# One scan instruction for both column blocks of a unit in a Mamba and mixture-of-experts layer

## The diff under test

A unit's two scans become one instruction over 512 columns. The first decay of each block is set to zero once and the activations fill columns 1 to 255, so that the second block starts afresh. In chunks that continue a sequence, the first decay (head, by ScalarE for 16 state indices at a time) is multiplied with the carried states once in a half chunk, and a small instruction per unit (`lead`) adds the result to the first product column of both blocks. Products are now formed two units ahead of the scan instead of one, behind the unit's scan and pieces, in the same two buffers.

```diff
             def exps(w):
-                at_least(act, s_scan, 2 * (w - EXP_SLOTS) + 2)
+                at_least(act, s_scan, w - EXP_SLOTS + 1)
...
-                    nc.scalar.activation(aexp[:, w % EXP_SLOTS, i, :], delta[:, c % 2, e, :], ACT.Exp,
+                    nc.scalar.activation(aexp[:, w % EXP_SLOTS, i, 1:CH], delta[:, c % 2, e, 1:CH], ACT.Exp,
                                          scale=Am[:, e, n:n + 1]).then_inc(s_a, 1)
+            def first_decays(w):
+                c, q, n = unit(w)
+                if c % CPB > 0:
+                    at_least(act, s_lead, lead_steps(w // N - 1))
+                    for i in range(2):
+                        e = 2 * q + i
+                        nc.scalar.activation(head[:, q, :, i], Am[:, e, :], ACT.Exp, scale=delta[:, c % 2, e, 0:1]).then_inc(s_a0, 1)
...
+            nc.gpsimd.memset(aexp[:, :, :, 0:1], 0.0).then_inc(rows_start, 1)
...
+            def carried_heads(w):
+                c, q, n = unit(w)
+                if c % CPB > 0:
+                    dve.wait_ge(s_cc, carry_copies(w - 2 * N + N - 1))
+                    dve.wait_ge(s_a0, 2 * lead_steps(w // N))
+                    v.tensor_tensor(head[:, q, :, :], head[:, q, :, :], carry[:, q, :, :], ALU.mult).then_inc(s_lead, 1)
+            def lead(w):
+                c, q, n = unit(w)
+                if c % CPB > 0:
+                    dve.wait_ge(s_lead, lead_steps(w // N))
+                    dve.wait_ge(s_b, w + 1)
+                    b = bps[w % IN_SLOTS][:, :, 0]
+                    v.tensor_tensor(b, b, head[:, q, n, :], ALU.add).then_inc(s_in, 1)
             def products(w):
                 dve.wait_ge(uu, w // N + 1)
                 dve.wait_ge(ld_bc[w // 2 % ROW_PAIRS], 16 * (w // 2 // ROW_PAIRS + 1))
-                at_least(dve, s_scan, 2 * (w - 2) + 2)
-                v.tensor_tensor(bps[w % 2][:, :, :], ups[:, :, :],
+                at_least(dve, s_scan, w - IN_SLOTS + 1)
+                v.tensor_tensor(bps[w % IN_SLOTS][:, :, :], ups[:, :, :],
                                 bcr[:, w % (2 * ROW_PAIRS), 0:CH].unsqueeze(1).to_broadcast([P, 2, CH]), ALU.mult).then_inc(s_b, 1)
-            def scan(w, i):
+            def scan(w):
                 c, q, n = unit(w)
...
-                dve.wait_ge(s_a, 2 * w + i + 1)
-                first = 0.0 if c % CPB == 0 else carry[:, q, n, i:i + 1]
-                v.tensor_tensor_scan(hb[:, w % STATE_SLOTS, i, :], aexp[:, w % EXP_SLOTS, i, :], bps[w % 2][:, i, :],
-                                     first, ALU.mult, ALU.add).then_inc(s_scan, 1)
+                dve.wait_ge(s_a, 2 * w + 2)
+                v.tensor_tensor_scan(hb[:, w % STATE_SLOTS].rearrange("p i t -> p (i t)"), aexp[:, w % EXP_SLOTS].rearrange("p i t -> p (i t)"),
+                                     bps[w % IN_SLOTS][:, :, :].rearrange("p i t -> p (i t)"), 0.0, ALU.mult, ALU.add).then_inc(s_scan, 1)
...
             for w in range(UNITS):
                 if w % 2 == 1 and w >= 3:
                     keep_carry(w - 3)
-                scan(w, 0)
-                if (w + 1) % N == 0 and w + 1 < UNITS:
-                    scale_by_delta(w + 1)
-                if w + 1 < UNITS:
-                    products(w + 1)
-                scan(w, 1)
+                scan(w)
                 for piece in at[w]:
                     do(piece)
+                if (w + 2) % N == 0 and w + 2 < UNITS:
+                    scale_by_delta(w + 2)
+                    carried_heads(w + 2)
+                if w + 1 < UNITS:
+                    lead(w + 1)
+                if w + 2 < UNITS:
+                    products(w + 2)
```

More of the change, by code:

```diff
@@ L89 @@
 EXP_AHEAD, PART_LAG, SUM_LAG = 2, 2, 4
+IN_SLOTS = 2
 DVE_DELTA = (0,)
@@ L153, in carry_copies, with lead_steps, led @@
     return sum(carried(2 * k // (2 * N)) for k in range(w // 2 + 1)) if w >= 0 else 0
+def lead_steps(r):
+    return sum(k // 2 % CPB > 0 for k in range(r + 1))
+def led(w):
+    return sum(k // (2 * N) % CPB > 0 for k in range(w + 1))
 LATER = {
@@ L208, in count_uses @@
     order = list(prologue())
-    for c in range(CHUNKS):
-        for place in pieces(c):
-            order += place
+    for place in places_of("PE"):
+        order += place
     order += epilogue()
@@ L275, in mamba_moe @@
         idx = sb("idx", [P, JT], I32)
-        whole = sb("whole", [P, TOPK * TT], I32)
         te = sb("te", [1, JT], I32)
+        whole = idx[:, 0:TOPK * TT]
         xch = sb("xch", [P, SUB, D])
@@ L289, in mamba_moe @@
         carry = sb("carry", [P, 2, N, 2])
+        head = sb("head", [P, 2, N, 2])
         aexp = sb("aexp", [P, EXP_SLOTS, 2, CH])
@@ L322, in mamba_moe @@
         ups = ctx.enter_context(nc.psum_tensor("ups", [P, 2, CH], F32))
-        bps = [ctx.enter_context(nc.psum_tensor(f"bps{i}", [P, 2, CH], F32)) for i in range(2)]
+        bps = [ctx.enter_context(nc.psum_tensor(f"bps{i}", [P, 2, CH], F32)) for i in range(IN_SLOTS)]
         yps = ctx.enter_context(nc.psum_tensor("yps", [P, SUB, 2 * P], F32))
@@ L338, in mamba_moe @@
         zero_set = sem("zero_set")
+        rows_start = sem("rows_start")
         xt_zero = sem("xt_zero")
@@ L374, in mamba_moe @@
         s_cc = sem("s_cc")
+        s_a0 = sem("s_a0")
+        s_lead = sem("s_lead")
+        s_in = sem("s_in")
         s_part = sem("s_part")
@@ L761, in _ @@
                     fill_ups(w + 2)
+                    first_decays(w + 2)
                 if w >= SUM_LAG and (w - SUM_LAG) % N == N - 1:
@@ L787, in parts @@
             def parts(k):
-                pool.wait_ge(s_scan, 4 * k + 4)
+                pool.wait_ge(s_scan, 2 * k + 2)
                 at_least(pool, s_sum, 2 * (k - PART_PAIRS) + 2)
@@ L1178, in keep_carry @@
                 if carried(c):
-                    dve.wait_ge(s_scan, 2 * (w + 1) + 2)
+                    dve.wait_ge(s_scan, w + 2)
+                    at_least(dve, s_lead, lead_steps(w // N))
                     slot = w % STATE_SLOTS
                     v.tensor_reduce(carry[:, q, n:n + 2, :], hb[:, slot:slot + 2, :, CH - 1:CH], AX.X, ALU.max).then_inc(s_cc, 1)
-            def scan(w, i):
+            def scan(w):
                 c, q, n = unit(w)
[L1185 to L1190, removed]
-                dve.wait_ge(s_a, 2 * w + i + 1)
-                first = 0.0 if c % CPB == 0 else carry[:, q, n, i:i + 1]
-                v.tensor_tensor_scan(hb[:, w % STATE_SLOTS, i, :], aexp[:, w % EXP_SLOTS, i, :], bps[w % 2][:, i, :],
-                                     first, ALU.mult, ALU.add).then_inc(s_scan, 1)
+                dve.wait_ge(s_b, w + 1)
+                at_least(dve, s_in, led(w))
+                at_least(dve, s_part, (w - STATE_SLOTS) // 2 + 1)
+                at_least(dve, s_cc, carry_copies(w - STATE_SLOTS))
+                if w == 0:
+                    dve.wait_ge(rows_start, 1)
+                dve.wait_ge(s_a, 2 * w + 2)
+                v.tensor_tensor_scan(hb[:, w % STATE_SLOTS].rearrange("p i t -> p (i t)"), aexp[:, w % EXP_SLOTS].rearrange("p i t -> p (i t)"),
+                                     bps[w % IN_SLOTS][:, :, :].rearrange("p i t -> p (i t)"), 0.0, ALU.mult, ALU.add).then_inc(s_scan, 1)
             lg, gt, eq, cand, oh1, gt2, oh2, msk = (rt[:, k] for k in range(8))
@@ L1387, in _ @@
             products(0)
+            products(1)
             at = places_of("DVE")
```

## The program it belongs to

```python
delta = jax.nn.softplus(x @ wd1.T @ wd2.T + wd2_b)      # (B, L, E), E = 512
A = -jnp.exp(A_log)                                      # (E, N), N = 16
Bm = x @ wB.T                                            # (B, L, N)
Cm = x @ wC.T
def step(h, inp):
    d_l, b_l, c_l, x_l = inp
    h = jnp.exp(d_l[:, :, None] * A) * h + (d_l * x_l)[:, :, None] * b_l[:, None, :]
    y_l = jnp.einsum('ben,bn->be', h, c_l)
    return (h, y_l)
```

## Where the time went without the edit

| what | value |
|---|---|
| time, median of 3 (lowest, highest) | 1264.67 us (1260.84, 1264.9) |
| span of the profiled execution | 1259.2 us |
| VectorE busy, whole span | 1153.9 us (92%) |
| VectorE busy from 400 to 1200 us | 773.96 of 800 us |
| ScalarE, GpSimd, TensorE busy, whole span | 1035.5, 1010.6, 1067.6 us |
| scan with a carried start, 128x256, 768 times | 546.3 us, mean 737 ns |
| scan without, 128x256, 256 times | 167.7 us, mean 676 ns |
| product bps, 128x512, 512 times | 346.9 us, mean 678 ns |
| GpSimd multiply part, 128x1024, 256 times | 619.8 us, mean 2437 ns |

### Profiler output for the unedited kernel

How to read it: one execution, slowest core, us unless ns; L and a number is a source line. 1 busy time by engine, 2 the same in 40 slices (tenths; PEclk the granted TensorE clock), 3 DMA queues, 4 the chain that set the end, 5 groups by cost and what they waited for, 6 DMA issues and landing times.

```text
span 1259.2 us, 20153 instructions
## 1 busy us (share of the span) xinstructions
PE 1067.6 (85%) x5406; PEld 798.1 (63%) x5406; DVE 1153.9 (92%) x2103; ACT 1035.5 (82%) x2223; POOL 1010.6 (80%) x626
## 2 busy tenths in 40 slices
PE   4378476488899989999999999899999999988866
PEld 3267375465666666676767676676766667666654
DVE  5986788789999899999999999999999999999995
ACT  4797398589898898889888898989889898988853
POOL 1498177668898989889898989889898898988764
PEclk8677697698999999999999999999999999999887
DMA  7476822744545454555545554555545455544545
GB/s 231 150 222 196 316 93 84 236 138 152 146 127 156 132 172 130 145 150 151 143 137 149 135 160 142 148 151 138 148 142 150 148 154 151 143 135 123 151 142 180
DMA packets 87119, 195.09 MB, mean 155 GB/s; under 512 B 11185, under 2 KB 47153, under 8 KB 86929
## 3 DMA queue, kind: packets, MB, share of 16 engines
q1 hardware_dynamic: 69008, 171.18, 41.6%
q0 software_dynamic: 17712, 22.55, 11.0%
q10 hardware_dynamic: 288, 0.07, 0.0%
HBM read 171.22 MB, written 26.48 MB: 157 GB/s over the span
## 4 chain that ended last, share of the span: by engine, by line
PE 33%; POOL 30%; issue 15%; ACT 13%; DVE 6%; DMA 2%; POOLq 0%; DVEq 0%; ACTq 0%; SPq 0%
POOL part L792 16%; PE yps L893 7%; PE bankH L1056 5%; PE bankX L1090 4%; ACT aexp L561 4%; POOL acc L854 4%; PE bankV L1080 4%; POOL tap L828 4%; PE bankG L933 3%; POOL scr L800 2%; PE bankV L933 2%; POOL x L830 2%; ACT L561 2%; DMA acc<-scr,idx 1%; ACT w L709 1%
## 5 line engine op out<-in xcount | busy, mean ns | idle before, releaser
L792 POOL TENSOR_TENSOR part<-hb,bcr 128x1024 f32<-128x1024 f32 x256 | 619.8, 2437 | 158.6 <-DVE hb L1193 125.8
L1193 DVE TENSOR_TENSOR_SCAN hb<-aexp,carry,bps 128x256 f32<-128x256 f32 x768 | 546.3, 736 | 17.5 <-ACT aexp L561 13.0
L561 ACT ACTIVATE aexp<-delta,Am 128x256 f32<-128x256 f32 x1024 | 443.3, 501 | 6.9 <-DVE hb L1193 4.1
L893 PE MATMUL yps<-idn,part 128*128 128x128 f32 x2048 | 295.3, 285 | 79.6 <-POOL part L792 63.0
L1172 DVE TENSOR_TENSOR bps<-ups,bcr 128x512 f32<-128x512 f32 x512 | 346.9, 678 | 4.5 <-DMA bcr<-brows 3.4
L893 PEld LDWEIGHTS yps<-idn,part 128*128 128x128 f32 x2048 | 247.4, 146 | 154.7 <-POOL part L792 73.7
L1193 DVE TENSOR_TENSOR_SCAN hb<-aexp,bps 128x256 f32<-128x256 f32 x256 | 167.7, 676 | 14.7 <-ACT aexp L561 13.6
L1090 PE MATMUL bankX<-w,scr 128*128 x568 | 138.7, 388 | 19.0 <-ACT scr L732 18.0
L1056 PE MATMUL bankH<-w,scr 128*128 x284 | 136.4, 603 | 3.1 <-issue 2.9
L1080 PE MATMUL bankV<-v,scr 128*128 x284 | 134.3, 595 | 2.3 <-ACT xin L614 1.9
L854 POOL DMA_INDIRECT acc<-scr,idx x71 | 114.0, 1605 | 24.1 <-DMA acc<-scr,idx 11.0
(11 more groups left out here) (181 smaller groups left out, 1621.7 us busy)
## 6 DMA issues: line engine op xcount, KB each, us to landing
bcr<-brows SPq DMA_DIRECT2D x256, 512.0 KB, 3.9
w<-in_W SPq DMA_DIRECT2D x2, 4096.0 KB, 20.5
xch<-in_x SPq DMA_DIRECT2D x16, 256.0 KB, 4.5
w<-in_x SPq DMA_DIRECT2D x4, 1024.0 KB, 9.7
xt<-scr SPq DMA_DIRECT2D x16, 256.0 KB, 2.7
acc<-scr SPq DMA_DIRECT2D x16, 256.0 KB, 2.9
v<-in_V SPq DMA_DIRECT2D x1, 4096.0 KB, 15.4
acc<-mst POOLq DMA_DIRECT2D x15, 256.0 KB
```

The source lines that it names most:

```text
L561: nc.scalar.activation(aexp[:, w % EXP_SLOTS, i, :], delta[:, c % 2, e, :], ACT.Exp, scale=Am[:, e, n:n + 1]).then_inc(s_a, 1)
L792: nc.gpsimd.tensor_tensor(part[:, slot:slot + 2, :, :], hb[:, state:state + 2, :, :], bcr[:, row:row + 2, CH:2 * CH].unsqueeze(2).to_broad ...
L893: mm = pe.matmul(yps[:, s, i * P:(i + 1) * P], part[:, w % (2 * PART_PAIRS), i, s * P:(s + 1) * P], idn[:, :], start=(n == 0 and s == 0 an ...
L1193: v.tensor_tensor_scan(hb[:, w % STATE_SLOTS, i, :], aexp[:, w % EXP_SLOTS, i, :], bps[w % 2][:, i, :], first, ALU.mult, ALU.add).then_inc ...
```

## Measured

Run time went up by 1.6%.

The change made the kernel slower: 1284.33 us (median of 4 runs, 1280.36 to 1286.46) against 1263.68 us before (1260.84 to 1264.9), a ratio of 1.0164 with a 95% interval of 1.0139 to 1.0188. The span of the profiled execution is 1283.9 us, against 1259.2 us.

A forecast was written before the change was run, and what follows sets the result against it. VectorE was taken as the bound: 75 us saved less 50 added gives 25 us less, and 12 us of new row waits leave 13, so 1264.7 - 13 = about 1252 us, range 1232 to 1274 us.

The forecast's parts named there:

- VectorE bounds the kernel: Where the change acts, VectorE was taken as the bound: busy 773.96 of the 800 us between 400 and 1200 us.
- The saving of one long scan over two short ones: VectorE's scans: one over 512 columns holds about 1.13 us; 69 us saved in 384 carried units, 6 in others, together 75.
- The wait for the scan: Product of unit w+2 behind scan w on VectorE: starts 0.13 us later in roughly 310 units, costing 40 us.
- The small addition in each carried unit (`lead`): On VectorE, 0.05 us in some 150 carried units with a piece between, 8 us; elsewhere hidden in the drain.
- The 24 head products: First decays times carried states on VectorE: the 24 instructions cost 2 us.
- New waits for row loads: Row pair of B and C: products one unit earlier leave about 1.5 us less slack, an estimated 12 us of waits.
- The strongest way to a slower kernel that the prediction named: GpSimd's lag makes VectorE wait 0.7 us or so for rows in 70 tiles, 49 us: 1289 us; slower given 0.25.

## Afterwards

### Why the prediction was wrong

The change merges two 256-column scans of VectorE into one of 512 columns, and moves each product behind the scan that frees its buffer. The prediction was 1252 us (1232 to 1274); measured were 1284.3 us, where 1263.7 were before. The main cause of the slowdown is the new wait of VectorE for its own scan: 374 of 512 products started 1.34 us behind the start of the scan in front of them, for which they wait, where the scan alone holds the engine 1.13 us. Putting the products at the new place in the old kernel, and nothing else, made it 52.3 us slower (1314.9 us). Taking the wait away from the changed kernel (its scans then read a constant buffer) made it 25.4 us faster (1258.9 us), and merely naming that wait first among the product's three made it 22 us faster (1262.1 us, equal to the kernel before).

- That VectorE bounds the kernel was right: it was busy 774 and 769 us of 800 in the steady part before and after, and GpSimd waited longer for the scans (148.9 against 125.8 us). It bounds by little, though. With the wait taken away VectorE lost 72 us of work and waiting for itself, 45 us came back as waits for other engines, and the kernel gained 25.4 us. The prediction took VectorE's sum as time one for one, gains and losses alike.
- The saving of one long scan over two short ones was forecast at 75 us. The one scan holds the engine 1.13 us, as forecast, against 1.29 us for two carried ones and 1.17 for two others. By single starts (0.65 us for a carried one, where the forecast took 0.655, and 0.59 us) that is 0.17 x 384 + 0.05 x 128 = 72 us. Right.
- The wait for the scan was forecast at 0.13 us in 310 units, 40 us. This step failed: its mechanism was right, its size was half. It was 0.21 us in 374 units, 79 us; of the 39 us too few, 30 lie in the 0.08 us and the rest in the number of units. The 0.13 us came from the product behind the scaling instruction (ups times delta), whose wait is the one named first. The wait for the scan is named last, and then the dependent instruction starts 0.13 us behind the end of the record instead of 0.03. The order of the waits alone accounts for 0.10 us of the 0.21: with that wait named first, and nothing else changed, the product started 1.24 us behind its scan instead of 1.34.
- The small addition in each carried unit (`lead`) was forecast at 8 us where it is not hidden: 0.07 us in 384 - 278 = 106 units, 7 us. Right.
- The 24 head products (first decays times carried states, once in a half chunk) were forecast at 2 us. Their records sum to 24 x 0.953 = 23 us, up to 3.1 us each, and they held VectorE 21 us to the next start. This was mis-sized: with one input taken from PSUM all were 0.19 us and the kernel took 1274.6 us, 9.7 us less.
- New waits for row loads were forecast at 12 us. They did not come (3.2 us, after 3.4). With the scan's wait named first they were 8.6 us. The strongest way to a slower kernel that the prediction named ended at 1289 us, near the measured time, but by 49 us of such waits; that it comes near is luck.
- Not forecast: the product's starts are 0.61 instead of 0.58 us ahead of the next one and its mean 697 instead of 678 ns, some 10 us in 512. Most of this goes with the wait. The 374 products that wait for the scan in front take 700 ns, as did the 36 in the old kernel that waited for the instruction in front of them; its 476 others took 676 ns (the 138 others of the changed kernel take about 689 ns). Why a product that had to wait takes longer is open.

The terms as measured are -72 + 79 + 7 + 21 + 10, less 3 us because the product no longer stands right behind the scaling (0.13 us in 27 places), less 19 us of waits for others that shrank (94 to 75 us). That is +23 us; the medians differ by 20.6 us and the two profiled executions by 24.7 us.

The Trainium skill bears on two of these. Its page "VectorE: DVE Perf Modes", section "The DRAIN you can't avoid", says of a chain of eight copies that a semaphore behind each costs nothing extra. The measurement here differs: a start that doesn't wait comes 1.13 us behind the scan, a waiting one 1.24 or 1.34 us. The Trainium skill's page "GPSIMD Engine Reference", section "Key points", says that GpSimd shares its SBUF interfaces with VectorE and contends with VectorE instructions that have two SBUF inputs. The head product agrees: 2.35 us with GpSimd's multiply under way and both inputs in SBUF, 0.19 us with one in PSUM.

### What to carry to other kernels

Before two instructions on a full engine are merged, look at what stood between them: here the product between two short scans hid the time until the earlier scan was done, and with it gone 374 of 512 units paid 0.21 us, where the merge saved 0.17 us in a carried unit and 0.05 us in another. Where an instruction must wait for the one just in front of it, name that wait first; it was worth 22 us here for no other change. A small elementwise instruction with both inputs in SBUF should not be put on VectorE's bounding path while GpSimd works in SBUF, and a gain on an engine that is 96% busy beside one at 93% should not be counted one for one: here VectorE was freed of 72 us and the kernel gained 25.

### What the runs showed of the hardware

- The order in which an instruction's waits are named changes when it starts. With the deciding wait first, the product started 0.03 us behind the end of the record it waited for (scan and scaling alike), with the deciding wait second or last 0.10 to 0.13 us behind it. In the traces the instruction's record holds the wait named first, and the others lie in a record of the sequencer in front of it (50 ns with two waits). That record stood between the scan's end and the late product's start; that this handing over is the whole delay is argued, not shown.
- A 128x512 product on VectorE took 676 ns, 582 ns to the next start, where it waited for nothing just in front, and 700 and 608 ns where it did (476 and 36 products of the kernel before).
- VectorE's 128x32 multiply of two SBUF tensors took 180 ns to 3121 ns, and 16 of the 24 ended 0.04 to 0.06 us behind a multiply of GpSimd; with one tensor in PSUM it took 186 to 191 ns, with GpSimd's multiply under way in 14 of 24.
- A scan holds VectorE 0.59 us to the next start for 256 columns and 1.13 us for 512; a carried start taken from SBUF adds 0.06 us. The merge thus saves 0.05 us where nothing is carried and 0.17 us where something is.
